# A planned order of work with two lanes of small phases: urgency, an earlier shift, a projection in pieces and column tiles

### Which function is being tuned?

```python
x = x + g * (attention(modulate(layernorm(x)), 16 heads of 64) @ W_out + b_out)   # layer 0, first half: project at the end
x = x + g * ff(modulate(layernorm(x)))                                            # layer 0, second half: mlp
# layer 1, a graph layer; A is an integer adjacency of 256 x 20 x 11
self_feat = concat(x, q) @ W_self.T + b_self
for d in range(2):
    cond, vb = A.sum(-1), A @ w_bias + b_bias                                     # "edges": depends on the adjacency alone
    aff = where(cond > 0, q_h @ k_h.T, NEG) + vb                                  # 16 heads, 20 keys
    output += einsum(softmax(aff), self_feat[:, :20], Wout[d]) + bout[d]
x = x + relu(self_feat + output)
# layer 2: norm 2a, attention with 16 heads of 8, projection, then x = norm 2b(x) + x
# layer 3: norm 3a, causal attention with 16 heads of 8, gated projection, norm 3b, gated mlp
```

### What does the change do?

- **Two lanes.** `LIGHT` is sorted by an urgency, and each step takes the first phase in that order that can start; a phase that has begun is finished first, and a `norm` is followed by the `qkv` or `mlp` that it feeds. `edges` and `layer1` form a second lane (`SIDE`) that advances by one tick per step beside the first. `edges` starts only when the first attention is at tick 24. `layer1` isn't run beside `mlp` and the norms that feed one.
- **Banks.** Bank 7 goes to the second lane's keys (14 in each `layer1`), to `qw` and to the second half of `ff`; bank 6 to the rest.
- **`layer1`** has 24 ticks. Keys and values share one bank use (`kv1`), the weights are made, transposed and copied at wider intervals, and the last product goes by column tiles: product c writes result rows 32c to 32c+31 alone, from values of 32 columns, and both directions add up in the bank, so DVE adds 2 results instead of 4.
- **Attention of layer 0** transposes the maxima one head sooner (`mT_step_of`): tick 6 of 8, ahead of the next pair of scores in the order of the banks, instead of tick 9 behind it.
- **`project`** starts 2 ticks before its attention's end, in three pieces, one in a step, each with its own wait; PE still meets the last piece at the attention's last tick. The DVE update comes one step later.
- **Waits.** `norm` gets one more tick between statistics and product (`FM_TICK` 6). `qkv` makes the values three ticks later. `STACK_TICKS` is 12. The values of layer 0 wait for `w0` alone. The zero fill of the operand stacks by POOL comes in two halves, the first at the middle of the attention.
- **Ring of `pt`**: the first heads of layer 2 take slots that layer 0 hasn't used.

```diff
-L1_MASK, L1_MAX, L1_EXP, L1_SUM, L1_WEIGHTS, L1_TURN, L1_COPY, L1_Y, L1_ADD = 1, 2, 3, 4, 4, 5, 6, 7, 8
+L1_START = 8
+L1_MASK, L1_MAX, L1_EXP, L1_SUM = 1, 2, 3, 4
+L1_WEIGHTS, L1_TURN, L1_COPY = [4, 5, 8, 10], [5, 7, 10, 12], [6, 8, 11, 13]
+L1_Y, L1_ADD = [9, 14], [10, 15]
...
+def urgency(phase):
+    name, *args = phase
+    if name == "norm" and args[0] == "0a":
+        return 0 if args[1] < ROOMS else 4
+    if name in ("project", "norm") and args[0] != "3b":
+        return {"project": 1, "2b": 2, "2a": 3, "3a": 3, "0b": 5}[name if name == "project" else args[0]]
+    return {"edges": 6, "late mods": 7, "layer1": 5, "norm": 8, "qkv": 9, "mlp": 9}[name]
...
-FM_TICK = 5
+FM_TICK = 6
+PROJECT_CHUNKS = {0: [(0, 3), (3, 6), (6, 8)], 2: [(0, 2), (2, 3), (3, 4)], 3: [(0, 2), (2, 3), (3, 4)]}
+PROJECT_EARLY = 2
-STACK_TICKS = 18
+STACK_TICKS = 12
...
-    return u % PT_RING if u < FIRST_LATE else (u - FIRST_LATE) % PT_LATE_RING
+    return u % PT_RING if u < FIRST_LATE else (u - FIRST_LATE + PT_RING) % PT_LATE_RING
...
-def mT_step_of(group):
-    return GH * (group + 1)
+SIDE = [("edges", b) for b in range(B)] + [("layer1", b) for b in range(B)]
+def mT_step_of(layer, group):
+    return GH * (group + 1) - (layer == 0)
...
-            return ("attention", *args) in ended
+            return ticks.get(("attention", *args), 0) >= TICKS["attention"] - PROJECT_EARLY
...
+    def next_light():
+        latest = next(reversed([p for p in ticks if p in LIGHT and p not in SIDE]), None)
+        if latest and latest not in ended:
+            return latest
+        if latest and latest[0] == "norm" and latest[1] in FEEDS:
+            return (*FEEDS[latest[1]], latest[2])
+        return next((p for p in LIGHT if p not in ended and p not in SIDE and p[0] not in ("qkv", "mlp") and can_start(p)), None)
...
-            phase = next((p for p in LIGHT if p not in ended), None)
-            if phase and (phase in ticks or can_start(phase)) and (turn == 0 or phase in begun or phase not in ticks):
+            phase = next_light()
+            if phase and (turn == 0 or phase in begun or phase not in ticks):
+                tick(phase)
+            phase = next((p for p in SIDE if p not in ended), None)
+            if turn == 0 and phase and (phase in ticks or can_start(phase)):
                 tick(phase)
...
+SIDE_KEYS = ("nz", "sf", "q1", "kv1", "y1", "s1", "wT", "qw")
+W_BANK_OF = {key: int(key[0] in SIDE_KEYS or (key[0] == "ff" and key[2] == 1)) for key in WORK}
...
-                    for c in range(chunks):
-                        ins = nc.tensor.matmul(bank(key)[:, 0:T], w[:, c, :], oT[:, b % ROOMS, c, :],
-                                               start=(c == 0), stop=(c == chunks - 1))
-                    done(ins, key)
+                    for first, last in PROJECT_CHUNKS[layer]:
+                        pe.wait_ge(o_done, O_BASE[layer, b] + last)
+                        for c in range(first, last):
+                            ins = nc.tensor.matmul(bank(key)[:, 0:T], w[:, c, :], oT[:, b % ROOMS, c, :],
+                                                   start=(c == 0), stop=(c == chunks - 1))
+                        if last == chunks:
+                            done(ins, key)
+                        yield
...
-                            for c in range(4):
-                                ins = nc.tensor.matmul(bank(key)[:, 0:128], vbd[:, d, c, :],
-                                                       wT[:, w % 2, c * 128:(c + 1) * 128],
-                                                       start=(c == 0), stop=(c == 3))
+                            for d in range(2):
+                                for c in range(4):
+                                    ins = nc.tensor.matmul(bank(key)[32 * c:32 * (c + 1), 0:128], vbd[:, d, c, :],
+                                                           wT[:, d, c * 128:(c + 1) * 128],
+                                                           start=(d == 0), stop=(d == 1))
```

More of the change, by code:

```diff
@@ L95, in after @@
[L95 to L104, removed]
-FM_TICK = 5
-Y_TICK = 2
-TICKS = {"late mods": 2, "norm": FM_TICK + 2, "edges": 8, "gv": H // 2 + 2 * NT + 1, "attention": 2 * STEPS, "project": 2,
-         "mlp": Y_TICK + 2, "layer1": 7 + L1_UNITS + L1_LAG + 1, "qkv": 5}
@@ new lines @@
+LIGHT = sorted([("late mods",)] + [(name, b) for name in ("edges", "layer1") for b in range(B)]
+               + [("norm", name, b) for name in ("0a", "0b", "2a", "2b", "3a", "3b") for b in range(B)]
+               + [("project", *a) for a in ATTENTIONS] + [("qkv", layer, b) for layer in (2, 3) for b in range(B)]
+               + [("mlp", layer, b) for layer in (0, 3) for b in range(B)], key=urgency)
+FM_TICK = 6
+Y_TICK = 2
+PROJECT_CHUNKS = {0: [(0, 3), (3, 6), (6, 8)], 2: [(0, 2), (2, 3), (3, 4)], 3: [(0, 2), (2, 3), (3, 4)]}
@@ L110 @@
+PROJECT_EARLY = 2
+TICKS = {"late mods": 2, "norm": FM_TICK + 2, "edges": 8, "gv": H // 2 + 2 * NT + 1, "attention": 2 * STEPS, "project": len(PROJECT_CHUNKS[0]) + 1,
+         "mlp": Y_TICK + 2, "layer1": L1_START + L1_TICKS, "qkv": 5}
+STACK_TICKS = 12
 EXTRA_EVERY = 4
@@ L233, in turned_heads, with mT_step, x_before, x_after @@
     return [n, n + 1] if 0 <= n < H and n % 2 == 0 else []
-def mT_step(i):
-    return next((g for g in range(GROUPS) if mT_step_of(g) == i), None)
+def mT_step(layer, i):
+    return next((g for g in range(GROUPS) if mT_step_of(layer, g) == i), None)
 SCHEDULE = schedule()
+LIGHT_ORDER = list(dict.fromkeys(phase for _, light in SCHEDULE for phase in light))
+NORMS = [p for p in LIGHT_ORDER if p[0] == "norm"]
+NORMS_TO_H = [p for p in NORMS if p[1] != "2b"]
+ENDED_ORDER = list(dict.fromkeys(phase for _, light in SCHEDULE[::-1] for phase in light[::-1]))[::-1]
+X_UPDATES = [p for p in ENDED_ORDER if p[0] in ("project", "mlp", "layer1") or p[:2] == ("norm", "2b")]
+QKVS = [p for p in LIGHT_ORDER if p[0] == "qkv"]
+MLPS = [p for p in LIGHT_ORDER if p[0] == "mlp"]
+def x_before(phase):
+    earlier = [p for p in ENDED_ORDER[:ENDED_ORDER.index(phase)] if p in X_UPDATES and p[-1] == phase[-1]]
+    return X_UPDATES.index(earlier[-1]) + 1 if earlier else 0
+def x_after(*phase):
+    return X_UPDATES.index(phase) + 1
+def h_after(name, b):
+    return NORMS_TO_H.index(("norm", name, b)) + 1
 def s_plan():
@@ L746, in layer1 @@
                     first = L1_UNITS * b
-                    for _ in range(7):
+                    for _ in range(L1_START):
                         yield
-                    for tick in range(L1_UNITS + L1_LAG):
+                    for tick in range(L1_TICKS):
                         i = tick - L1_MASK
@@ L1650, in qkv @@
                     done(ins, key)
+                    for _ in range(3):
+                        yield
                     key = ("v", layer, b)
```

284 lines of the change are left out of this document (151 added, 133 removed).

### Where does the old version spend its time?

The page is one execution under the profiler, slowest core; times in us unless marked ns, Lnnn a source line. Parts: engine busy times, 40 slices in busy tenths (PEclk is TensorE's granted clock), DMA queues, the critical chain, the costliest instruction groups (busy, mean ns, idle before and its releaser), DMA issues. The chain is left out here.

```text
span 549.1 us, 9302 instructions
## 1 busy us (share of the span) xinstructions
PE 434.4 (79%) x3196; PEld 283.1 (52%) x3196; DVE 316.5 (58%) x854; ACT 282.0 (51%) x597; POOL 177.9 (32%) x226
## 2 busy tenths in 40 slices
PE   2885888889898988888978868847887768877865
PEld 2552354556465555555566536424444556756643
DVE  2478774435754366543556585737767676575621
ACT  2322354374453645527444845623756655767653
POOL 2901221231623217562566252302222322231200
PEclk9988899999999999989988988976889998999996
DMA  8914200000000000013001300223030313040000
GB/s 248 219 9 46 31 1 1 1 1 1 0 1 2 2 0 1 2 34 82 1 1 35 82 0 2 63 69 96 20 87 27 99 33 91 1 106 30 2 11 10
DMA packets 33014, 21.24 MB, mean 39 GB/s; under 512 B 22472, under 2 KB 31048, under 8 KB 31432
## 3 DMA queue, kind: packets, MB, share of 16 engines
q1 hardware_dynamic: 32968, 20.65, 15.7%
HBM read 16.97 MB, written 3.67 MB: 38 GB/s over the span
## 5 line engine op out<-in xcount | busy, mean ns | idle before, releaser
L911 ACT ACTIVATE pt<-psum 128x512 f32<-128x512 f32 (+1 forms) x192 | 106.0, 556 | 91.0 <-PE psum L1450 40.5
L1080 DVE TENSOR_REDUCE negm<-psum 128x2 f32<-128x512 f32 x128 | 84.4, 685 | 36.6 <-PE psum L1398 19.0
L707 POOL TENSOR_TENSOR pairsum<-pt 128x256 f32<-128x256 f32 x64 | 46.7, 730 | 152.5 <-ACT pt L911 151.7
L718 POOL COPY big<-mT 32x1024 bf16<-32x1024 bf16 x32 | 33.4, 1043 | 115.0 <-ACT mT L903 114.5
L1426 PE MATMUL psum<-big 128*128 128x256 bf16 (+1 forms) x256 | 50.8, 268 | 12.0 <-POOL big L718 9.7
L1077 DVE TENSOR_REDUCE negm<-psum 128x3 f32<-128x384 f32 x64 | 35.2, 554 | 20.4 <-PE psum L1386 20.0
L1445 PE MATMUL psum<-big 64*128 64x256 f32 x256 | 40.5, 408 | 2.9 <-ACT pt L911 2.9
L1121 DVE TENSOR_TENSOR oT<-psum,rden 128x256 f32<-128x256 f32 x64 | 26.7, 418 | 26.8 <-ACT rden L927 23.9
L1349 PE MATMUL psum<-hT,pt 128*128 128x256 f32 x128 | 36.8, 422 | 1.6 <-DVE pt L1049 0.8
L1007 DVE SCALAR_TENSOR_TENSOR xT<-psum,mods_all,xb 128x256 f32<-128x256 f32 x20 | 9.7, 484 | 48.4 <-PE psum L1538 31.5
L1474 PE MATMUL psum<-pt,room 128*64 128x256 f32 x256 | 36.5, 408 | 0.0
(11 more groups left out here) (184 smaller groups left out, 902.4 us busy)
## 6 DMA issues: line engine op xcount, KB each, us to landing
big<-scratch SPq DMA_DIRECT2D x48, 192.0 KB
scratch<-room SPq DMA_DIRECT2D x48, 64.0 KB, 2.0
adj_s<-adj SPq DMA_DIRECT2D x16, 110.0 KB, 3.9
w0s<-w SPq DMA_DIRECT2D x1, 1536.0 KB, 9.8
w3s<-w SPq DMA_DIRECT2D x1, 1088.0 KB, 12.4
room<-wqk SPq DMA_DIRECT2D x2, 512.0 KB, 7.0
xT<-x_t SPq DMA_DIRECT2D x4, 128.0 KB, 7.2
w1s<-w SPq DMA_DIRECT2D x1, 512.0 KB, 10.2
```

The lines of the kernel that those rows point to most:

```text
L707: nc.gpsimd.tensor_tensor(pairsum[:, u % SUM_RING, :], pt[:, pt_slot(u), 0:T], pt[:, pt_slot(u), T:2 * T], ALU.add).then_inc(pairsum_ready, 1)
L718: nc.gpsimd.tensor_copy(stacks[SHIFT_ROW:128, b % ROOMS, 0, GH * g:GH * (g + 1), :], mT[SHIFT_ROW:128, at % 2, :].unsqueeze(1).broadcast_t ...
L911: nc.scalar.activation(pt[:, pt_slot(u), 0:width], psum[:, ST_BANK + u % 2, 0:width], ACT.Exp, scale=EXP_SCALE[layer]).then_inc(pt_ready, 1)
L1080: ins = nc.vector.tensor_reduce(negm[:, g, 0:NT, j], bk.rearrange("p (q k) -> p q k", q=NT), AX_X, ALU.max, negate=True)
```

### How long did it take before?

| | |
|---|---|
| median of 3 runs | 552.02 us (548.39 to 552.18) |
| the profiled execution | 550.9 us |
| its span, first to last instruction | 549.1 us |
| mean granted clock of PE | 0.938 of full speed |
| PE busy | 434.4 us, 79% of the span |
| DVE, ACT, POOL busy | 316.5, 282.0, 177.9 us |

### What happened to the run time?

New time over old: 0.9411, so faster.

The changed kernel takes 519.16 us (median of 4 runs, 517.74 to 519.42), the kernel before, beside it, 552.1. The ratio is 0.9411, 95% interval 0.9366 to 0.9456: 6% faster. The forecast was 531.0 with a range of 510 to 552; the narrower range that the prediction gives the forecast itself, 520 to 538, misses the time by 0.8 us. The direction held, and the experiments show that the sum was near for partly wrong reasons.

A forecast was written before the change was run, and what follows sets the result against it. The prediction took PE as the bound: its own work, its waits and stretches at half clock. Its terms summed to -19.9 us, taking the profiled 550.9 us to 531.0, with a range of 510 to 552.

The forecast's parts named there:

- Start, -5: Steps from 24 to 73 us: three of four `edges` leave, two norms come in, `late mods` only moves: -5 us.
- Norms out, `edges` in, bank: Layer 0's full stretches: two norms leave, -3.2 us; `edges` of three batches enter, +3; second lane's one bank, +3.
- Shift, -2.5: Layer 0's transposition of the maxima one head sooner: half of 5.2 us of later waits goes, -2.5 us.
- Column tiles, -11.2 in all: Last product of `layer1`: 2.8 us saved a batch, -5.6 in layer 0's full stretches and 5.6 within the middle's sum.
- Bank, +3: Second lane: each of 56 `layer1` keys waits until DVE or ACT has read the one before: +3 us, ends 0 and 49.
- rival (1): Second lane's one bank makes PE wait 0.88 us at every key: 49 us instead of 3, 577 us; chance 0.15.
- Middle, -11.0: Stretch before attention (2,3): 136.6 to 125.6 us, from 94.5 us of PE work at 79% busy, plus a 9 us load wait.
- Rival (2): The middle doesn't pack, steps get longer as they get fewer: middle 134.4 us, total 540; chance 0.18.
- pieces: Six projections of layers 2 and 3, three quarters ahead of the last wait: 1.0 us each, -6 us at the end.
- the tick: One more tick between a norm's statistics and its product: -2 of 13.8 us of waits.
- End, +1.4: From attention (2,3) on: moved norm +1.6, load waits +3.2, half clock +4.6, projections -6, norm's added tick -2: +1.4 us.
- Rival (3): The middle packs as layer 0 does, at 89%: middle 107.7 us, total 513; chance 0.12.

The follow-up runs named there:

- `edges` at tick 6: Changed kernel with EDGE_TICKS 6 in place of 24, so edges stand at steps 14 to 45 instead of 32 to 63: 526.57 us, ratio 0.9507.
- the four parts undone: Changed kernel with projections in one piece, full columns, the shift one head later and FM_TICK 5: 559.13 us, ratio to the kernel before 1.0104.
- the lanes alone: Changed kernel keeping only work order, banks, longer `layer1`, STACK_TICKS and smaller waits, without projection pieces, column tiles, earlier shift and FM_TICK 6: 559.13 us, 1.0104.

### Why the prediction came out as it did

Part by part, in the order of the sum.

**Start, -5: hardly there.** Up to (0,1) 2.3 us went in one profile and none in the other, and PE stands idle 12.9 us there (47.60 less 34.70), before 12.5. Nor is the 2.3 safe: the kernel before with column tiles alone, whose work up to there is that of before, takes 70.5. The step that failed: that the waits go with three of four `edges`, and that `late mods` "only moves". A wait of 3.20 us for a maximum stayed, where over 1 us was named as a sign against, and DVE's rows of the changed kernel show what stands ahead of that maximum:

```profile
55.24 0.68 DVE L1223 COPY qw_all<-psum 1x512 f32<-1x512 f32 x1
55.96 1.29 DVE L1131 TENSOR_REDUCE negm<-psum 128x2 f32<-128x512 f32 x2
```

L1223 is the last of `late mods`' small operations, which hold DVE from 52.35 to 55.92; PE waits from 54.61. Before, four `edges` operations stood ahead of the maxima, from 47.82 to 49.99, in the wait of 3.44; the last two of them:

```profile
48.87 1.12 DVE L1188 TENSOR_REDUCE cond<-adj_s 128x40 f32<-128x440 int32 x2
```

So one thing in DVE's queue took the place of another. That the place of `edges` matters as well is shown by `edges` at tick 6.

**Norms out, `edges` in, bank: +2.8 against +11.3.** With the four parts undone layer 0's rest is 11.3 us longer than before. `edges` was sized at 3 with ends 0 to 10.4: the waits for DVE's maxima and copies alone grew by 5.2 us there. The norms were to take 3.2 us away: 1.4 us of PE went, but its waits for `xn` are 3.3 us for 3.0. An mlp's 2.0 us came in, and about 3 us more are the clock; how much of that belongs to `edges` is not shown. In the changed kernel this is not seen, because the shift turned sooner hardly waits there: 1.4 us, with the shift at its old place 9.5.

**Shift, -2.5: measured -9.** It was sized by the waits it had, 5.2 us, halved. It had to be sized by the waits it would have had in the new order, and by the half clock, which in that profile followed two of them.

**Column tiles, -11.2 in all: measured -7.4 to -7.9.** The rate held nearly: 0.58 us per token tile, not 0.50, so 2.6 us of PE a batch (3.8 less 1.16). The Trainium skill ("TensorE: Matmul & The Clock Gate", section "Measured speedup vs the span model") gives 3.07 times for four row tiles, from which the prediction worked out an estimate of 1.2 us a batch; the measured 1.16 is nearer to that than to the row's 1.0. What did not hold is that PE's time is the kernel's time in layer 0's full stretches: 3.7 us went there for 5.6 forecast, since the longer product also fills waits for weights; in the middle it was 5.5 for 5.6.

**Bank, +3, and rival (1): fell.** PE's waits for DVE at the second lane's score product and at the turning of its weights come to 1.3 and 0.4 us in the rows above, 0.03 us a key for 56 keys; it had to be 0.43 (with the four parts undone it is 3.6 us in all at the score product). This is read from the trace of after; the second lane with two banks was not tried.

**Middle, -11.0: measured -14.7.** PE's work in it was forecast at 94.5 us and is 94.60; the wait at 9 us and is 8.23, with the first score at 364.27 for "near 365"; there is none at (2,2). (From layer 0's last `gv` to (2,3) the plan saves 26 steps, not 25; no term of the sum uses it.) The term that was off is the packing: 94.60 in the 113.7 us outside that wait is 83%, not 79. But the reason given, that attentions now follow each other every 31 steps, was wrong: with the four parts undone they do so too, and the middle takes 133.3 us. Rival (2), that it doesn't pack, thus holds for the lanes alone (-3.3) and fell for the change as a whole. Undone singly, pieces, tiles and the tick give back 3.7, 5.5 and 2.8 us of it by the table.

**End, +1.4: measured -3.9 and -1.7 in the two profiles.** The loads of (3,0) and (3,2) are later than forecast, as PE's rows show:

```profile
392.81 0.29 PE L1437 MATMUL psum<-big 72*128 72x128 bf16 x1 [5.74 <-DMA big<-scratch]
...
442.95 0.23 PE L1437 MATMUL psum<-big 72*128 72x128 bf16 x1 [2.41 <-DMA big<-scratch]
```

8.8 us with a third one, for 2.9 before, so +5.9, not +3.2. Against it, the half clock behind (2,3)'s wait was counted at 4.6 and lies mostly inside the wait itself: only some 5 us at half follow (364.9 to 370), worth 2.6 at most. The tick was counted at 2 and is worth 6 over the whole kernel. The pieces were counted at 6 for layers 2 and 3; whole, they cost these two parts 3.7 and 2.6, and layer 0, which was counted at nothing, 5.5, some 1.5 of it by the clock.

**The sum.** Without tiles, shift, pieces and tick the prediction's terms make -19.9 + 21.7 = +1.8 us; measured +5.4 (559.13 less 553.75). With them 38.9 us go, not 21.7. The lanes were priced about right in total by errors that cancel: in the profile with the four parts undone layer 0's rest is 8.5 us dearer than its terms (+11.3 for +2.8), and what follows (2,3) is 7 us cheaper (+2.3 for +9.4, the end without pieces and tick). The miss of 12 us sits in the four small parts: the shift, the pieces and the tick were sized at 10.5 and showed 22.8 to 24.3 one at a time, the tiles 11.2 and 7.4 to 7.9; the 7 to 9 us that the four show together beyond that are within the noise. Rival (3) gave 513 by a middle of 107.7 us; the middle is 121.9, so its number came near for a reason that is not there.

**What stays open.** What the new order is worth once the four parts are there: the kernel before with all four was not run. Two of them alone bring 6.6 and 3.7 us there; if the pieces and the tick brought in the old order what they do in the new one (about 8 and 6 us, an estimate), it would stand near 529, 9 us above the changed kernel. And how much of `edges`' cost is wait and how much half clock, since one profile of each kernel carries the clock of that one execution.

### What carries over to other kernels?

A new order of work mostly moves waits. Price it together with the parts that move an instruction behind or ahead of what it waits for: here the lanes alone lost 1%, and with four parts of some lines each the change brings 6%. Size such a part by the waits that it would have in the new order, not by those in the old trace, and look at everything that the new order puts into the queue ahead of a maximum: a phase that "only moves" can take the place of the one that left. Busy time saved on PE is not worth its face value even in its fullest stretches, where the work had filled a gap: 3.7 us of 5.3 in layer 0.

### What was not expected of the hardware?

With the shift at its old place, waits of 2.30 and 2.15 us, in a stretch where PE is busy 87% of the time, were each followed by PE at 1.2 GHz (0.55 granted from 100.0 to 103.5), which cost another 1.4 us behind the first. But a wait doesn't always bring it. The wait of 3.20 us at 57.81 in the changed kernel was followed by full clock, the same wait in its second profile by half (60.7 to 63.7 at 0.50):

```profile
58.93 0.60 PE L1538 MATMUL psum<-pairsum,ones 128*64 128x256 f32 x4
```

```profile
59.53 0.27 PE L1462 MATMUL psum<-identb,m 128*128 128x128 bf16 x2 [3.19 <-DVE m L1158]
...
60.65 1.04 PE L1538 MATMUL psum<-pairsum,ones 128*64 128x256 f32 x4
```

So one and the same kernel is not granted the same clock each time (per kernel: span, mean clock):

```profile
core 0: 517.7 us, clock 0.954
```

```profile
core 0: 522.6 us, clock 0.931
```

Where they differ most is up to attention (0,1), the second profile's window being

```profile
21.20:74.00 52.80, 40.71 (x226) 23.39 (x228) 30.83 (x80) 17.25 (x37) 13.64 (x19) 0.81 0.19 21
```

for 47.60 us at 0.96 in the first. PE is busy 6.0 us longer in it (40.71 for 34.70) with the same 226 instructions. By the mean clock 20.1 us of it are at half, (1 - 0.81) x 2 x 52.80, for 3.8: 16.3 us more at half clock, and the stretch 5.2 us longer. The Trainium skill ("TensorE: Matmul & The Clock Gate", section "Terms") puts the penalty at about the throttled time times the share of pulses that is lost, an estimate of 8.1 us here. The measurement decides: in this stretch PE is idle 12.1 us of 52.80, and half clock that falls beside a wait cost less than its half here.
